# The first experts' second offset: one one-row 32-bit product, or three 16-bit parts in one three-row product

## What was changed

All eight rows of `b2` are loaded once, onto three partitions. VectorE takes the upper 16 bits of each value (themselves a 16-bit float), subtracts, takes the upper 16 bits of what is left, subtracts, and takes the rest. A column of the identity matrix picks part 0 for partition 0, part 1 for partition 1 and part 2 for partition 2. The result is stored as bfloat16, and a product of three rows of ones with it, in 16 bits, lays the sum of the three parts in PSUM. TensorE waits for the split before its first block; VectorE does it before its sort.

```diff
--- before.py
+++ after.py
@@ -1280,7 +1280,9 @@
         w1s = [s.sb(f"w1s{n}", [P, 2, HID], F32) for n in range(2)]
         w2s = [s.sb(f"w2s{n}", [P, FC, D], F32) for n in range(2)]
         b1s = [s.sb(f"b1s{n}", [P, FC], F32) for n in range(2)]
-        b2s = [s.sb(f"b2s{n}", [1, D], F32) for n in range(2)]
+        b2_all, b2_left = s.sb("b2_all", [3, EXPERTS, D], F32), s.sb("b2_left", [3, EXPERTS, D], F32)
+        b2_part, b2_bf = s.sb("b2_part", [3, EXPERTS, D], F32), s.sb("b2_bf", [3, EXPERTS, D], BF16)
+        ones_bf = s.sb("ones_bf", [3, P], BF16)
         x = [s.sb(f"x{n}", [P, 4, D], F32) for n in range(2)]
         xt = [s.sb(f"xt{n}", [P, 2, W], F32) for n in range(2)]
         hid = [s.sb(f"hid{n}", [P, FC, W], F32) for n in range(2)]
@@ -1291,8 +1293,8 @@
         sort_ps = [s.ps(f"sort_ps{h}", [P, 512])[:, :] for h in range(2)]
         r = Records(s, w, plan, sort_ps[0])
         weights, x_loaded, y_stored = ([s.sem(f"{n}{h}") for h in range(2)] for n in ("weights", "x_loaded", "y_stored"))
-        turned, xt_done, hid_mult, hid_done, y_mult, y_done = (s.sem(n) for n in (
-            "turned", "xt_done", "hid_mult", "hid_done", "y_mult", "y_done"))
+        turned, xt_done, hid_mult, hid_done, y_mult, y_done, b2_in, split, b2_done = (s.sem(n) for n in (
+            "turned", "xt_done", "hid_mult", "hid_done", "y_mult", "y_done", "b2_in", "split", "b2_done"))
         places = turn_places(w, first, last, NB * 6)
         with nc.Block() as block:
             @block.sync
@@ -1304,7 +1306,6 @@
                     sp.dma_start(w1s[n][:, :, :], w1[e, :, :].rearrange("(c p) f -> p c f", p=P)).then_inc(weights[n], 16)
                     sp.dma_start(w2s[n][:, :, :], w2[e, :, :].rearrange("(c p) d -> p c d", p=P)).then_inc(weights[n], 16)
                     sp.dma_start(b1s[n][:, :], b1[e, :].rearrange("(c p) -> p c", p=P), allow_slow_non_contiguous=True).then_inc(weights[n], 16)
-                    sp.dma_start(b2s[n][:, :], b2[e:e + 1, :]).then_inc(weights[n], 16)
 
                 def store(g):
                     sp.wait_ge(y_done, g * 4 + 4)
@@ -1316,6 +1317,7 @@
                     sp.dma_start(x[g % 2][:, :, :], xv[g, :, :, :]).then_inc(x_loaded[g % 2], 16)
                     if g == 0:
                         load_weights(0)
+                        sp.dma_start(b2_all[:, :, :], b2.unsqueeze(0).to_broadcast([3, EXPERTS, D])).then_inc(b2_in, 16)
                     if g % BLOCKS == 1 and g < NB - BLOCKS:
                         load_weights(g // BLOCKS + 1)
                     if g >= 2:
@@ -1342,10 +1344,11 @@
 
                 turn_rows(0, 0)
                 turn_rows(0, 1)
+                pe.wait_ge(b2_done, 1)
                 for g in range(NB):
                     n = g // BLOCKS % 2
                     pe.wait_ge(xt_done, g * 2 + 2)
-                    pe.wait_ge(weights[n], 64 * (g // BLOCKS // 2 + 1))
+                    pe.wait_ge(weights[n], 48 * (g // BLOCKS // 2 + 1))
                     for fc in range(FC):
                         h = g * FC + fc
                         if h >= HB:
@@ -1362,7 +1365,7 @@
                         if m >= 2:
                             pe.wait_ge(y_done, m - 1)
                         out = y_ps[q % 2][:, 0:D]
-                        nc.tensor.matmul(out, k.ones[0:1, :], b2s[n][:, :], start=True, stop=False)
+                        nc.tensor.matmul(out, ones_bf[:, :], b2_bf[:, g // BLOCKS, :], start=True, stop=False)
                         for fc in range(FC):
                             if q == 0:
                                 pe.wait_ge(hid_done, g * FC + fc + 1)
@@ -1381,7 +1384,7 @@
                 copy_turned(0, 1)
                 for g in range(NB):
                     n = g // BLOCKS % 2
-                    act.wait_ge(weights[n], 64 * (g // BLOCKS // 2 + 1))
+                    act.wait_ge(weights[n], 48 * (g // BLOCKS // 2 + 1))
                     for fc in range(FC):
                         h = g * FC + fc
                         act.wait_ge(hid_mult, h + 1)
@@ -1398,6 +1401,24 @@
 
             @block.vector
             def _(dve):
+                def split_offsets(link):
+
+                    link(nc.vector.memset(ones_bf[:, :], 1.0))
+                    dve.wait_ge(b2_in, 16)
+                    for row in range(3):
+                        own = k.ident[0:3, row:row + 1]
+                        link(nc.vector.tensor_scalar(b2_left[:, :, :].bitcast(I32), b2_all[:, :, :].bitcast(I32), 16, 16,
+                                                     ALU.logical_shift_right, ALU.logical_shift_left))
+                        if row < 2:
+                            link(nc.vector.tensor_tensor(b2_all[:, :, :], b2_all[:, :, :], b2_left[:, :, :], ALU.subtract))
+                        if row == 0:
+                            link(nc.vector.tensor_scalar(b2_part[:, :, :], b2_left[:, :, :], own, None, ALU.mult))
+                        else:
+                            link(nc.vector.scalar_tensor_tensor(b2_part[:, :, :], b2_left[:, :, :], own, b2_part[:, :, :], ALU.mult, ALU.add))
+                    link(nc.vector.tensor_copy(b2_bf[:, :, :], b2_part[:, :, :]))
+                    dve.sem_inc(b2_done, 1)
+
+                split_offsets(Chain(dve, split))
                 sort_on_vector(nc, dve, w, first, last, sort_ps)
                 records_on_vector(nc, dve, k, w, r)
```

## The program it belongs to

```python
def _L0_ffn_ref(h, gate_w, gate_b, w1, b1, w2, b2):
    ...
    buf = jnp.zeros((E, C, D), dtype=h.dtype).at[idx, pos_safe].set(x, mode='drop')
    hmid = jax.nn.relu(jnp.einsum('ecd,edf->ecf', buf, w1) + b1[:, None, :])
    ybuf = jnp.einsum('ecf,efd->ecd', hmid, w2) + b2[:, None, :]
```

## Baseline

| what | value |
|---|---|
| measured time, median of 3 | 8323.17 us (8318.33 to 8335.4) |
| profiled execution, span | 8317.0 us |
| PE busy over the span | 5661.3 us (68%) |
| DVE, ACT, POOL busy over the span | 4712.1, 3743.0, 5105.2 us |
| PE busy in the stretch 2700 to 3000 us | 295.21 us, granted clock 1.00 |
| DVE busy in the same stretch | 264.73 us |
| offset product (L1365) | 256 records, 128 products; median 426 ns of one record |
| L1369, the eight products behind it | 2048 records, 476.3 us busy |
| load of `b2s` (L1307) | 8 times, median 3418 ns at its queue |

### Its profile

One profiled execution on the slowest core, in us unless ns is written; L12 is line 12 of the kernel. 1 busy time (PEld: TensorE's weight loads), 2 busy tenths in 40 slices (PEclk: granted clock), 3 DMA queues, 4 the chain that ended last, 5 costly groups with the idle time before them and its releaser, 6 DMA issues. The chain is left out here.

```text
span 8317.0 us, 94016 instructions
## 1 busy us (share of the span) xinstructions
PE 5661.3 (68%) x21918; PEld 4426.8 (53%) x21918; DVE 4712.1 (57%) x8946; ACT 3743.0 (45%) x9836; POOL 5105.2 (61%) x4772
## 2 busy tenths in 40 slices
PE   5555555555568999954455555555556999999957
PEld 4344444444455666633344444444455888777846
DVE  6455555655677888937544444444566544444334
ACT  3666666666541222213366666666622322222224
POOL 4777777777642222223377777777744777777761
PEclk9777777777759999977677777777775999999978
DMA  5334434333421111135333333333336222222247
GB/s 148 111 112 115 115 114 115 107 104 101 115 87 63 41 51 41 44 74 164 105 104 103 104 103 104 104 104 104 100 87 173 63 60 58 55 59 56 63 136 266
DMA packets 537139, 817.36 MB, mean 98 GB/s; under 512 B 123187, under 2 KB 407976, under 8 KB 536520
## 3 DMA queue, kind: packets, MB, share of 16 engines
q0 software_dynamic: 200736, 454.79, 20.8%
q1 hardware_dynamic: 335882, 356.57, 13.4%
HBM read 606.07 MB, written 206.47 MB: 98 GB/s over the span
## 5 line engine op out<-in xcount | busy, mean ns | idle before, releaser
L825 PE MATMUL part<-rows,spread 128*128 x6656 | 2289.3, 518 | 1744.2 <-SPq L765 1574.9
L825 PEld LDWEIGHTS part<-rows,spread 128*128 128x128 f32 x6656 | 1753.7, 270 | 2277.3 <-issue 1906.1
L804 DVE TENSOR_TENSOR agg<-agg,part 128x256 f32 x3328 | 1403.6, 422 | 1870.0 <-PE part L825 1544.4
L787 POOL DMA_INDIRECT rows<-f,row x1568 | 1564.3, 998 | 514.5 <-issue 477.3
L787 POOL DMA_INDIRECT rows<-h,row x1568 | 1528.5, 975 | 506.2 <-issue 477.3
L844 ACT ACTIVATE spread<-iota,place 128x128 f32<-128x128 f32 x3328 | 1016.9, 388 | 1530.4 <-PE part L825 1433.7
L1710 POOL DMA_INDIRECT rows<-gat,src x1122 | 1258.7, 1122 | 341.9 <-issue 341.9
L850 ACT ACTIVATE spread<-spread,weight 128x128 f32<-128x128 f32 x3328 | 1017.3, 388 | 14.0
L1785 PE MATMUL hid_ps<-ft,w 128*128 128x256 f32 x3136 | 739.0, 388 | 64.8 <-ACT hid L1842 49.3
L1795 PE MATMUL y_ps<-w,hid 128*128 128x256 f32 x3136 | 716.9, 382 | 0.0
L397 POOL COPY spare<-pay 128x1024 f32<-128x1024 f32 x105 | 222.3, 2117 | 785.0 <-DVE pay L384 505.7
(11 more groups left out here) (380 smaller groups left out, 6250.3 us busy)
## 6 DMA issues: line engine op xcount, KB each, us to landing
x<-x SPq DMA_DIRECT2D x56, 896.0 KB, 9.1
expert_rows<-y SPq DMA_DIRECT2D x196, 256.0 KB, 2.3
made<-expert_rows SPq DMA_DIRECT2D x14, 3584.0 KB, 19.4
rows<-f,row POOLq DMA_INDIRECT x1568, 2.8
rows<-h,row POOLq DMA_INDIRECT x1568, 2.8
rows<-gat,src POOLq DMA_INDIRECT x1122
xbuf<-zero SPq DMA_DIRECT2D x128, 128.0 KB
x<-xbuf SPq DMA_DIRECT2D x32, 512.0 KB, 5.0
```

The lines of the kernel that those rows point to most:

```text
L787: pool.indirect_dma_start(out=rows[:, u, :], out_offset=None, in_=table, in_offset=bass.IndirectOffsetOnAxis(ap=q.row[:, c:c + 1], axis=0) ...
L804: nc.vector.tensor_tensor(sum_t, sum_t, part[:, p % NB, 0:D], ALU.add).then_inc(added, 1)
L825: nc.tensor.matmul(part[:, p % NB, 0:D], spread[:, p % (2 * BANKS), :], row_p, start=True, stop=True).then_inc(multiplied, 1)
```

## Measured

The kernel needs nearly the same time, 0.32% less.

The changed kernel takes 8295.84 us (median of 5, 8281.21 to 8310.17), the kernel before 8323.17 us: 27.3 us less, a ratio of 0.9968 with a 95% interval of 0.9958 to 0.9978. Times of one kernel differ by some 30 us, so I also read the experts' stage alone in the traces: from the start of TensorE's first turning of rows to the start of the product of `plan_sums`, its last there. Before it lasts 1101.9 us (2522.85 to 3624.76), after 1070.9 us (2535.21 to 3606.12), 31.0 us less.

The account below looks back on a forecast made before the run. The prediction took TensorE to set the pace of the first experts' stage. Its terms were 41 us less from the offset products and 16 us more for the split: 25 us less, 8298 us, range 8280 to 8315.

Parts of the forecast that it names:

- TensorE sets the pace, and the stage's gain reaches the end: First experts' stage: TensorE busy 295.2 of 300 us, so time taken from it shortens the stage and moves the end.
- The split costs 16 us in the path: Stage start: TensorE stands still during nine linked VectorE instructions, 16 us; 20 us if integer shifts run at half rate.
- The product saves 0.32 us: Offset product, 128 times: 0.43 us becomes 0.11 us in 16 bits, few-row load changes staying as they are; 41 us less.
- The sort's turns cost nothing: VectorE's sort beside TensorE: its 78.0 us of slack over 13 turns loses only some 3 us per turn.
- The other side, 8340 us: Short product hides no weight load, saving only 0.1 us each; a 20 us split outweighs it, with turn waits; slower: 0.06.

Follow-up runs that it names:

- the split alone: Kernel before with the load of all eight offsets, the split and TensorE's wait added, old one-row 32-bit product kept: 8341.63 us against 8323.18.
- the kernel with the early split: Changed kernel with parts on 24 partitions of 256 values, loaded first in the stage, and a 24-row 16-bit product masked by expert: 8278.34 us.
- the later wait: Changed kernel with TensorE's wait for the split moved from ahead of the first hidden product to ahead of the first output tile: 8285.52 us.

## Review

### Why the prediction came true, and which of its terms were off

**Outcome.** The forecast was 8298 us, 25 us less, in a range of 8280 to 8315 us; the kernel took 8295.8 us, 27.3 us less (8323.2 before). The main cause: the product that lays the offset, 128 times before eight others, costs TensorE 0.415 us less each time (a block of 512 rows went from 31.71 to 30.05 us), which is 53 us on an engine that sets the stage's pace; 16 us of them go to the split ahead of the first block, and 6 us to new waits for VectorE and to the slower turn behind one of them.

**TensorE sets the pace, and the stage's gain reaches the end: right.** With the product left out the kernel was 76.9 us faster, with the split alone 18.5 us slower. The stage's change in the traces (31.0 us less) and that of the times (27.3 and again 27.7 us less) both lie in the interval that the measured times give, 18 to 35 us less.

**The split costs 16 us in the path: right.** It was summed from the 1.29 us of a sign flip of 2048 elements, for five steps, and twice the 1.23 us of a two-input step of 1024 elements, for four. Its nine steps took 15.6 us, and the first hidden product came 16.4 us later in the stage than before. Integer shifts cost 1.22 us, no more than the sign flip, so the 20 us that the range allowed for did not come. With TensorE's wait for the split moved behind the first block's hidden products only 4.8 us of the stage came back, since VectorE is needed at a sort turn four chunks later; with the split on 24 partitions of 256 values, loaded first, all 16.3 us did.

**The product saves 0.32 us: the mis-sized term.** I took a quarter of the 0.43 us that a 32-bit product's columns need and held the cost of changing to a load of few rows and back to be the same in both forms. The columns' share is right: with all 128 rows a 32-bit product costs 0.43 us and a 16-bit one 0.11 us. But the old product cost 0.82 us and the new one costs 0.405 us. The part that few rows add fell too, from 0.39 to 0.30 us, from one row in 32 bits to three in 16. One record of the weight load of the offset's ones fell by as much, from 0.183 to 0.090 us; but a 32-bit product has two of them, which overlap, and that the load's length is the reason was not tested by itself. 41 us were forecast from this term, 53 us came.

**The sort's turns cost nothing: wrong by 6 us.** TensorE turns VectorE's sort keys at fourteen fixed places between its products, and VectorE's slack of 78 us over 13 waits there was treated as an even 6 us at each, of which 3 us would go. It is uneven: at two turns there was too little, and TensorE now waits 3.7 and 1.1 us there, 4.8 us more in all than before. The turn behind the longer wait then takes 6.6 us and not 5.7, at a granted clock of 0.74 on average and not 1.00. With the turns spread over 95% of the stage's places in place of 90% (in the kernel with the early split) both waits vanished, and the stage was 53.5 us shorter than before, the whole of 128 savings. The two errors, 12 us too little saved and 6 us of waits left out, partly cancel, and left the sum 6 us short in the stage. That the total came within 3 us of the forecast is therefore in part luck.

**The other side, 8340 us: did not come about.** Its thought was that the short product hides no weight load of the next 32-bit one, so that only 0.1 us is saved each time. The saving was 0.415 us. Something of few rows does stay unhidden (0.30 us), but in the old product it was 0.39 us.

**What the change leaves.** What the short product still pays is mostly not its columns: 0.30 of its 0.405 us go with its few rows. In 16 bits 3 rows and 24 rows cost alike, 72 and 128 rows only 0.11 us. Why few rows cost is not shown. On this the Trainium skill, "TensorEngine Tiling (Array Packing)", section "Key Properties", says that changing the tiling mode drains TensorE. The same page of the Trainium skill, section "Available Configurations", lists modes of 32, 64 and 128 rows. That 24 rows pay and 72 do not would fit, if a plain product of few rows counts as such a mode, which the page does not say; no run here tried 25 to 71 rows or saw the drain itself. The Trainium skill's "TensorE: Matmul & The Clock Gate", section "LDWEIGHTS (loading the stationary operand)", says that a weight load's time does not depend on its rows; the traces agree nearly for the load itself (0.090 us for 3 rows, 0.098 us for 72 and 128), so a longer load is not what makes few rows cost more.

### What to carry to other kernels

A product of one or a few rows between products of 128 can cost two to four times its columns (here 0.82 us for 0.43 us, 0.405 us for 0.11 us): try filling the rows with zeros before shortening the type. The 32-bit product over 128 rows, with no split at all, was 45.5 us faster than the kernel before, where the change was 27.3; with 16 bits, 128 rows, the split early on 24 partitions and the sort's turns at 95% it was 91.7 us faster (8238.97 us beside 8330.62). Work that must precede a stage was cheap here when it was spread over partitions and placed where TensorE waited for its loads anyway, and slack in a coupled engine has to be read at each meeting point, not as a mean.

### What the runs showed of the hardware beyond what was expected

- A 32-bit product of 256 columns over 1 row took 0.39 us longer in its place than one over 128 rows, and a 16-bit one over 3 or 24 rows 0.30 us longer than over 128; 72 rows took no longer than 128. In 16 bits one row and three rows left the tiles 3.86 us apart alike.
- Spreading 2048 values of a partition over eight partitions of 256 brought a shift from 1.22 to 0.28 us and a subtraction of two inputs from 2.28 to 0.41 us.
- After TensorE had stood still for 3.7 us at a turn, the turn took 6.6 us in the change and 7.2 us with the later wait, and not 5.7 (granted clock 0.74 on average in the first); after 8.9 us it took 7.3 us, at 0.58.
- The fourteen traces enter the experts' stage anywhere from 2522.9 to 2536.5 us, though the instructions ahead of it are the same in all kernels: half the change's whole effect, which the stage's own length leaves out. Whether a start belongs to a kernel or to an execution is open.
